# A bias row folded into the low-rank matmul of a bf16 linear layer

## What was changed

The host appends the bias as a 33rd row to `BmTd`. A new tile `sproj2` of 33 rows holds the gated projection in rows 0 to 31 (it lay in `nt` before) and ones in row 32, written once by a memset. One 33-row matmul stands where the one-row and the 32-row matmul stood. The load of the bias into `biasrb2` is gone from the setup.

```diff
-    BmTd = dti("BmTd", [32, D4])
+    BmTd = dti("BmTd", [33, D4])
...
-        biasrb2 = sb("biasrb2", [1, D4], BF16)
...
-        tk_bb = gdma("GS", biasrb2[0:1, :], biasd.ap())
         gdma("GS", onesrb[0:1, :], onesrd.ap())
-        t_bB = tk_bb
+        t_bB = sy.tok("GS")
...
-        bmtb = sb("bmtb", [32, D4], BF16)
+        bmtb = sb("bmtb", [33, D4], BF16)
+        sproj2 = sb("sproj2", [33, TT], BF16)
...
-        sprojb = nt[0:32, 0:TT]
+        sprojb = sproj2[0:32, 0:TT]
...
+        t_onerow = vch(V.memset, sproj2[32:33, :], 1.0)
...
-                    T.matmul(ps[bi][0:128, 0:512], onesrb[0:1, :],
-                             biasrb2[0:1, os * 512:(os + 1) * 512], start=False, stop=False)
-                    sy.waits("T", [t_sp])
+                    sy.waits("T", [t_sp, t_onerow])
                     lm = T.matmul(ps[bi][0:128, 0:512],
-                                  sprojb[:, tb * 128:(tb + 1) * 128],
-                                  bmtb[:, os * 512:(os + 1) * 512], start=False, stop=True)
+                                  sproj2[0:33, tb * 128:(tb + 1) * 128],
+                                  bmtb[0:33, os * 512:(os + 1) * 512], start=False, stop=True)
...
-    BmTh = np.ascontiguousarray(
-        np.asarray(inputs["L0_ffn_Bm"], dtype=f32).transpose(0, 2, 1).reshape(32, D4))
+    BmTh = np.ascontiguousarray(np.concatenate([
+        np.asarray(inputs["L0_ffn_Bm"], dtype=f32).transpose(0, 2, 1).reshape(32, D4),
+        np.asarray(inputs["L0_ffn_b"], dtype=f32).reshape(1, D4)], axis=0))
```

## The program it belongs to

```python
def _L0_ffn_ref(x, W, b, A, Bm, Wr):          # x: tokens x 4096
    SCALE = 16.0 / 8.0
    base_out = jnp.einsum('bsi,oi->bso', x, W) + b
    gates = jax.nn.softmax(jnp.einsum('bsi,ei->bse', x, Wr), axis=-1)   # 4 experts
    proj_r = jnp.einsum('bsi,eri->bser', x, A)                          # rank 8 each
    lora_out = jnp.einsum('bser,eor->bseo', proj_r, Bm)
    lora_mix = jnp.einsum('bse,bseo->bso', gates * SCALE, lora_out)
    return base_out + lora_mix

x = L0_attn_u
x = _layernorm(x + _L0_attn_ref(x, ...), axis=-1)    # a long convolution along 4096
x = _layernorm(x + _L0_ffn_ref(x, ...), axis=-1)
```

## Where the time went without the edit

| | |
|---|---|
| time, median of 2 runs | 1850.89 us (1850.62 to 1851.15) |
| the profiled execution's own time | 1852.72 us |
| its span, slowest core (core 7) | 1851.7 us |
| spans of the 8 cores | 1808.4 to 1851.7 us |
| PE (TensorE matmul) busy | 1370.9 us, 74% |
| VectorE, ScalarE busy | 353.8 us, 298.3 us |
| mean granted TensorE clock, core 7 | 0.903 |

### One profiled run, no edit

The page is one execution under the profiler, slowest core; times in us unless marked ns, Lnnn a source line. Parts: engine busy times, 40 slices in busy tenths (PEclk is TensorE's granted clock), DMA queues, the critical chain, the costliest instruction groups (busy, mean ns, idle before and its releaser), DMA issues.

```text
span 1851.7 us, 15596 instructions; the slowest of 8 cores (1808.4 to 1851.7 us)
## 1 busy us (share of the span) xinstructions
PE 1370.9 (74%) x5948; PEld 570.0 (31%) x5948; DVE 353.8 (19%) x607; ACT 298.3 (16%) x588; POOL 58.8 (3%) x83
## 2 busy tenths in 40 slices
PE   0155557249958776678999996799999688999960
PEld 0125522113323222222444431244444222444420
DVE  2331000050000000515100041530000506200025
ACT  0032236100000000640000035100000550000000
POOL 3000001000000000000000000000000000000000
PEclk9999999659979888888999998799999997999985
DMA  4000026932998994163525306163352152624204
GB/s 84 13 6 12 1 13 92 197 119 40 197 196 171 205 192 135 23 205 130 233 102 193 114 1 158 69 269 128 149 169 59 23 204 85 267 103 182 91 1 182
DMA packets 72928, 222.83 MB, mean 120 GB/s; under 512 B 10821, under 2 KB 60085, under 8 KB 68470
## 3 DMA queue, kind: packets, MB, share of 16 engines
q0 software_dynamic: 58544, 154.10, 34.2%
q1 hardware_dynamic: 14310, 67.73, 10.4%
HBM read 205.32 MB, written 67.43 MB: 147 GB/s over the span
## 4 chain that ended last, share of the span: by engine, by line
PE 51%; DMA 13%; DVE 13%; another core or an unknown queue 10%; ACT 7%; issue 4%; POOL 1%; DVEq 1%; SPq 0%; ACTq 0%; POOLq 0%
PE ps L959 40%; DMA wtb<-WT 6%; DVE bnbuf L105 4%; DMA uTb<-uT 3%; DVE nt L105 2%; DVE r1b L105 2%; ACT uTb L110 2%; ACT r1b L110 2%; PE ps L963 2%; PE ps L891 1%; PE ps L966 1%; DMA o<-outf 1%; PE ps L282 1%; ACT carry L110 1%
## 5 line engine op out<-in xcount | busy, mean ns | idle before, releaser
L959 PE MATMUL ps<-wtb,r1b 128*128 128x512 bf16 x3968 | 896.8, 385 | 70.5 <-DVE wtb L105 70.5
L959 PEld LDWEIGHTS ps<-wtb,r1b 128*128 128x128 bf16 x3968 | 382.7, 99 | 576.3 <-issue 148.4
L110 ACT CAST scr<-ps 128x512 bf16<-128x512 f32 x64 | 37.5, 587 | 1003.6 <-PE ps L966 841.7
L105 DVE CAST scr<-ps 128x512 bf16<-128x512 f32 x64 | 44.3, 692 | 596.1 <-PE ps L966 592.4
L105 DVE BATCH_NORM_STATS2 bnbuf<-scr 128x6 f32<-128x512 bf16 x128 | 88.9, 694 | 14.1 <-DVE scr L105 0.7
L812 PE MATMUL ps<-r1b,onescb 128*1 128x512 bf16 x128 | 51.5, 402 | 44.3 <-ACT uTb L110 41.0
L110 ACT ACTIVATE uTb<-r1b 128x512 bf16<-128x512 bf16 x128 | 80.5, 629 | 12.8 <-ACT r1b L110 1.5
L110 ACT CAST r1b<-ps 128x512 bf16<-128x512 f32 x128 | 75.0, 586 | 26.0 <-PE ps L842 12.9
L105 DVE TENSOR_TENSOR wtb<-wtb,eyeb 128x128 bf16<-128x128 bf16 x32 | 7.2, 225 | 375.0 <-DMA wtb<-WT 372.5
L923 PE MATMUL ps<-wtb,r1b 128*128 128x512 bf16 x128 | 52.8, 575 | 27.4 <-DVE r1b L105 27.4
L105 DVE TENSOR_SCALAR outf<-scr,bnagg,sigcol 128x1024 f32<-128x1024 bf16 x64 | 52.0, 813 | 106.7 <-DMA o<-outf 104.7
(11 more groups left out here) (595 smaller groups left out, 786.3 us busy)
## 6 DMA issues: line engine op xcount, KB each, us to landing
wtb<-wscr POOLq DMA_DIRECT2D x24, 4096.0 KB, 13.7
wtb<-WT POOLq DMA_DIRECT2D x8, 4096.0 KB, 54.1
wscr<-wtb SPq DMA_DIRECT2D x8, 4096.0 KB, 21.4
o<-outf SPq DMA_DIRECT2D x64, 512.0 KB, 3.1
uTb<-uT POOLq DMA_DIRECT2D x16, 1024.0 KB, 14.7
g<-cvb_re POOLq DMA_DIRECT2D x1, 1024.0 KB, 7.4
g<-cvb_im POOLq DMA_DIRECT2D x1, 1024.0 KB, 10.3
catb<-CatA POOLq DMA_DIRECT2D x1, 288.0 KB, 7.9
```

The source lines that it names most:

```text
L105: t = sy.inc("V", fn(*a, **kw))
L110: t = sy.inc("S", fn(*a, **kw))
L959: T.matmul(ps[bi][0:128, 0:512], r1b[:, it * TT + tb * 128: it * TT + (tb + 1) * 128], wtb[par][:, it * 512:(it + 1) * 512], start=(it == ...
```

## On the chip

Faster: a run takes 1.1% less time than it did.

The kernel after is faster by 1.1%: the ratio of its times to those of the kernel before is 0.9891, with a 95% interval of 0.985 to 0.9932. On the 1850.93 us of before that is 20 us (13 to 28 us by the interval). The median of its 11 runs is 1836.49 us; in three of them the cores of one die took longer at a lower clock, and every ratio and mean over runs given here leaves such runs out. The profiled execution took 1831.74 us.

The account below looks back on a forecast made before the run. The prediction took TensorE to bound tiles 1 to 3 and float32 weight loads tile 0; gains of 22 us (tiles 1 to 3), 2 us (tile 0) and 1 us (setup) made 25 us, so 1826 us, range 1815 to 1840 us.

Parts of the forecast that it names:

- the gain is the distance between starts: Linear layer units: matmuls overlap, so removing the one-row matmul saves 0.23 us per unit, 7.55 to 7.32 us, not 384 ns.
- the term of 22 us: Tiles 1 to 3, bound by TensorE: 96 units on the path, each 0.23 us shorter, give 22 us.
- tile 0 gives back 2 of its 7 us: Tile 0: 7 us come off TensorE, which waits for float32 weight loads; 2 us return through earlier load issues.
- the setup gives 1 us: Setup: one small load less, worth perhaps 1 us; the added memset is one short instruction, done once.
- 33 rows stream as fast as 32: Merged closing matmul: expected as fast, since one-row and 32-row matmuls last nearly alike, 384 and 377 ns.
- The rival that the 33rd row would cost over 0.23 us: Merged matmul or its weight load takes a slower form; time stays 1851 us or rises to about 1860; no separate chance.
- 22 + 2 + 1 us: Forecast gain of 25 us: 22 in tiles 1 to 3, 2 in tile 0, 1 in the setup.
- small term: Either the 2 us forecast for tile 0 or the 1 us forecast for the setup.
- The large term: The 22 us forecast for tiles 1 to 3, from 96 units at 0.23 us each.
- the two small ones: The 2 us forecast for tile 0 and the 1 us forecast for the setup.

## Review

### Why the prediction was right, and where its sizes were off

The prediction was 1826 us, 25 us less than before, with a range of 1815 to 1840 us; by the ratio the kernel after takes 1831 us. A unit is one PSUM bank's work in the linear layer: 32 matmuls of 128 rows for the weights and the closing one or two. Each core has four tiles of 32 units; in tile 0 the weights arrive in float32 by long loads, in tiles 1 to 3 in bf16.

**The main cause.** The one-row bias matmul took one full place in TensorE's stream of 512-column matmuls in each unit of the linear layer, and in tiles 1 to 3 that stream is the path. The distance between units fell from 7.55 to 7.33 us; 96 units x 0.216 us = 20.7 us, and the measured gain is 20 us (ratio 0.9891, interval 0.985 to 0.9932). With this matmul left out and nothing else changed the distance is the same 7.33 us and the ratio 0.9859 (0.9804 to 0.9914); with 96 more of them in tiles 1 to 3 their blocks are 19.9 us longer.

**That the gain is the distance between starts, not the 49.2 us the page shows as busy: right.** The page gives the matmul 384 ns, but the next starts 0.22 us later. The slot was sized at 0.23 us from two rounded starts, the chain has 0.216 us over many units, so the term of 22 us was 20.7 us. The Trainium skill, TensorE: Matmul & The Clock Gate, Back-to-back issue gap, gives N / 2.4 + 2.5 ns as the gap of an isolated matmul of N columns at the full clock, for 512 columns an estimate of 216 ns. The traces agree even in a dense stream: with a granted clock of 1.00, 33 matmuls take 7.12 us. The same section gives about 131 ns as the sustained gap for 512 columns. That does not hold here, and the measurement decides.

**That tile 0 gives back 2 of its 7 us, since TensorE there waits for loads: open.** That it waits is right: 54 to 71 us per core before. How much comes back, the runs do not agree on. With the matmul left out in tile 0 only, the ratio is 1.001 (0.9982 to 1.0038), and the mean of the cores is 2.0 us lower. But with it left out in all tiles the mean of the cores fell by 29.0 us (1835.4 to 1806.4 us), 8 us more than tiles 1 to 3 explain, and in the profile after the change tile 0 is 7.7 us shorter on the mean of the cores, with no longer waits (61.6 against 62.4 us). Such a difference of two profiles is no proof, since one kernel with the same matmuls in tile 0 had it 11 us longer. The metric takes the slowest core, and in the two profiles its tile 0 was as long as before (318.5 against 318.8 us), with 79.1 us of waits against 70.5 us. Tile 0 is not bound by the loads alone: 96 more matmuls there, 20.7 us, cost 12 us (ratio 1.0064). Each load is issued only when an earlier block's matmuls end, which I take for the reason; no run changed that order. A wait also costs clock: in the slowest core before, the 32 matmuls after a wait of 22.6 us took 8.74 us instead of 7.01 us, with a granted clock of 0.50 at their start.

**That the setup gives 1 us: right in the trace, lost later.** The first wait for the small loads ends at 13.8 us instead of 14.5 us in the slowest core. The first work after the large load that follows starts at 37.3 us instead of 38.4 us on the mean of the cores; in three other kernels that keep the bias load it is 38.1 to 38.4 us. At tile 0's block nothing of it is left (419.7 against 419.4 us).

**That 33 rows stream as fast as 32, since rows hardly enter: right here, wrong as a rule.** Behind and before matmuls of 128 rows, 33 and 32 rows give the same 7.33 us. But the row count enters where it changes. All units measured follow from two prices, taken from these same runs: 0.216 us for each 512-column matmul, and 0.10 us each time the row count goes to another class (1 to 32, 33, 128 are the classes seen).

| unit | matmuls | changes | worked out | measured |
|---|---|---|---|---|
| closing matmul of 128 rows | 33 | 0 | 7.13 | 7.12 |
| after (33 rows), or 32 rows without the bias | 33 | 2 | 7.33 | 7.33 |
| before: 1, then 32 rows | 34 | 2 | 7.54 | 7.55 |
| 1, then 33 rows | 34 | 3 | 7.64 | 7.65 |
| 1, 1, then 32 rows | 35 | 2 | 7.76 | 7.76 |

From 1 to 32 rows there is no price, from 1 to 33 there is. The change removed a matmul but no change of row count, so the merged unit still paid 0.2 us. The rival that the 33rd row would cost over 0.23 us and eat the gain did not come true; with the one-row matmul kept beside the 33-row one it cost 0.10 us per unit, and that kernel took 1.0062 of the time before. The trace shows how: a weight load is normally made ahead of its matmul, and at a change of row class it starts with the matmul.

By the Trainium skill, TensorE: Matmul & The Clock Gate, The mechanism, the engine pulls a weight load ahead of running matmuls when its row group (its strip of the array's rows) does not conflict with theirs or it goes to the background weight buffer. The traces agree that loads run ahead (0.21 us with equal rows) and stop doing so at a change of class (0.00 to 0.01 us); which conflict is meant they cannot tell. The Trainium skill, same page, Step-by-step: what each phase is for, says that the row count does not matter for the load's time. The load itself does last 0.09 to 0.10 us for 1, 33 and 128 rows, but the stream loses 0.10 us around it.

**The sum.** 22 + 2 + 1 us was forecast. The traces show 20.7 us in tiles 1 to 3 (20.0 us in the blocks' lengths), 1 us in the setup that did not reach the end, and in tile 0 all of the 6.9 us on the mean of the cores but nothing in the slowest core. The 25 us forecast lie within the interval of the gain (13 to 28 us), so the time alone does not tell which small term was too high. The large term was right for its reason; that the time came out near is no evidence for the two small ones.

### What to carry to other kernels

A matmul of one row costs TensorE as much as one of 128 rows with the same columns, so fold a bias row, or any small term that goes to the same accumulation, into a matmul that is there anyway, and price it by the distance between starts in the chain, not by the busy time of its group. Then look at which row counts follow each other: padding the last matmul with zeros to the rows of the others gained about as much again per unit (0.21 us beside 0.22 us; ratio 0.9761 for both together, 0.9891 for the fold alone). What is saved on an engine that waits for loads in that stage can become waiting, above all in the slowest core, which sets the time.

### What the runs showed of the hardware that I had not expected

- Zero rows are cheaper than missing ones. With 95 rows of zeros in the closing matmul a unit takes 7.12 us instead of 7.33 us, since both weight loads around it then run ahead of their matmuls.
- 1 and 32 rows behave as one class, 33 as another, 128 as another than both: 0.22 us from 1 to 32 rows, 0.32 us from 1 to 33, 0.32 us from either to 128. Where else the bounds between classes lie was not tried.
- Tile 0, where eight cores load float32 weights at once, differs between kernels by up to 11 us on the mean of the cores with the same matmuls in it (309.1 us before, 320.1 us with the extra matmuls in tiles 1 to 3 only). The cause stays open.
